# Fifty products of zeros instead of 38 at the head of TensorE's queue in a decoder layer

## The chip, the cores and the metric

The kernel runs on the 8 cores of one Trainium2 chip. Each core computes half of the rows of one batch entry. The time is the device time of the slowest core in microseconds (us); lower is better.

## The reference

One layer of a decoder on x (4 x 256 x 128) with a context of 4 x 1601 x 64, in float32. Cut to what is computed:

```python
x = x + attn(layernorm(x), w_qkv, w_out, head_scales)     # causal, 8 heads of 16, scores + head_scale * geo
x = x + xattn(layernorm(x), ctx, ctx, Wq, bq, Wk, bk, Wv, bv)   # one head of 128 over 1601 keys
x = x + ffn(layernorm(x), ...)   # top 2 of 8 experts (128 -> 512 -> 128, gelu) + a shared one, row-normalised
```

In the self attention `scores = where(tril, q @ k.T / sqrt(16), -inf) + head_scales * geo`, where geo is the product of two projections of q and k on fixed directions of each head. The causal mask is what the first real matmuls of the kernel write.

## The kernel before

Each core has 128 rows of its own and the 128 other rows of its batch entry (for keys and values). All eight cores run the same program, with no exchange between them; whether the other half is visible is data (`seen`, 0 or -1e30). Every engine has its instructions written out by hand, in order, with semaphores between the engines. There is no loop on the device: the Python loops unroll to 364 matmuls in all.

The order at the head of the program, on each engine:

- SyncE starts the transfers: x_in (L287), xT_in, qv_in, cross_in, the context, and the weights of the experts. ScalarE starts key_in (L619).
- VectorE clears the tile `zeros` (L722), then fills constants, waits for x_in, and takes the mean and variance of both halves of x (L729 to L735). Then come geo (L739), and xcT, the centred x (L743), which needs the transposed means.
- GpSimd builds `identb`, the causal half of `masks` and `ident`, and raises the variances to the power -0.5 (rstd, L319).
- ScalarE waits for x_in and fills the second half of `masks` from it (L621), copies wkg out of PSUM (L623), and rstdT (L625).
- TensorE waits for `zeros`, then runs `busy(WARM_START)`: products of a 128x128 bf16 tile of zeros with itself into the bank `prod`, which nothing reads. Each is one matmul and one weight load. Behind them it waits for the causal mask and for `seen`, and writes the masks of heads 0 and 2 into the banks of their scores (L365, `mask(h)`), the transposed means (L374), the masks of heads 4 and 6, the product L380 for the keys, two more products of zeros (L383, recorded as L358), the transposed rstd (L386), q (L392), k (L398), v (L400), and then the scores of the heads (L405), which are added to the masks.

A mask is a matmul of 128x256, so it can't start until GpSimd and ScalarE have written `masks`. After the scores come the softmax, the sums with the values, the cross attention with its 1601 keys, and from about 29 us on the nine experts, whose matmuls (L573 and L588) and gelus alternate.

Lines that the text speaks of: L47 `WARM_START`, L355 to L358 `busy`, L361 the call, L363 to L365 `mask`, L367 and L368 the waits ahead of the first mask, L374, L380, L383, L386, L392, L405. A line of a helper stands for all its calls: L358 is each product of zeros from `busy` (38 + 2), L611 is each copy by ScalarE.

Of the kernel before, what the change touches and what calls it, by code (L numbers as in the profile page):

```python
# [43 lines left out]
SHARE = 0.1  # L44
PEAK_EPS = 1e-6 / SHARE
MASKED = -1.0e30
WARM_START = 38  # L47

WARM_SCORES = 3
W = 2 * D  # L50
# [28 lines left out]
def decoder_half(nc, x_pack, xT, key_pack, qv_pack, cross_pack, ctxT, ffn_pack, down_b, expert_w, out):  # L79
    with ExitStack() as st:  # L80
# [270 lines left out]
        def _(pe):  # L351
# [3 lines left out]
            def busy(n):  # L355

                for _ in range(n):
                    mm(prod[:, 0:P], zeros[:], zeros[:], start=True, stop=True)  # L358

            pe.wait_ge(zeros_ready, 1)  # L360
            busy(WARM_START)  # L361

# [631 lines left out]
```

## Time and profile before

| | us |
|---|---|
| median of 3 runs | 52.39 (52.36 to 52.42) |
| profiled execution | 52.78 |
| its spans, fastest and slowest core | 48.3 and 49.5 |

The span goes from the first to the last instruction of a core. The profiled execution's own time is that of the slowest core with what lies around the span. Engines: PE is TensorE's matmuls, PEld its weight loads, DVE is VectorE, ACT ScalarE, POOL GpSimd. In a timeline a row holds the start in us, the duration of the whole group in us, the engine, the line, the operation with its tiles, and how many instructions are merged (x38). In brackets stands the idle time of the engine ahead of it and what ended that. A matmul's duration includes its way through the array, so that successive ones overlap; the distance between starts tells the clock. The clock of a core in the view of the cores is a mean over its span.

### The profile page before, as it was taken

To read this page: it belongs to the slowest core of one execution; us is meant where nothing else is said; L and a number is where in the kernel's file an instruction comes from. 1 tells how busy PE (TensorE), PEld (TensorE's weight loads), DVE (VectorE), ACT (ScalarE), POOL (GpSimd) and SP (SyncE) were. 2 spreads that over 40 slices of the span, in tenths; PEclk is the share of its full clock that TensorE was granted. 3 is DMA by queue.
4 is the path that set the end of the run, shared out by engine and by line. 5 is a ranking of instruction groups with operands and counts; after the bars stand their busy time and mean duration, and the time that the engine had idled before them with its cause. 6 is when DMAs were issued, how large, how long until landed. Compare 5 with 4: busy or idle time off the path is not lost.

```text
span 49.5 us, 1026 instructions; the slowest of 8 cores (48.3 to 49.5 us)
## 1 busy us (share of the span) xinstructions
PE 44.2 (89%) x364; PEld 38.1 (77%) x364; DVE 28.1 (57%) x96; ACT 26.3 (53%) x86; POOL 5.8 (12%) x19
## 2 busy tenths in 40 slices
PE   1999999999999999999999659999999999999500
PEld 2999897554556899846999539999999999999300
DVE  0938037399999541358969533418999425418430
ACT  0911022599943448619969532599954864771000
POOL 4701810000000004000000040480000000000000
PEclk9999999999999999999999999999999999999999
DMA  0498999989999999998710000000000000000001
GB/s 0 86 291 151 237 241 183 200 299 437 387 371 397 318 298 338 298 273 318 262 71 7 0 0 0 13 7 0 0 0 0 0 0 0 0 0 0 0 0 53
DMA packets 1668, 6.85 MB, mean 138 GB/s; under 512 B 320, under 2 KB 960, under 8 KB 1280
## 3 DMA queue, kind: packets, MB, share of 16 engines
q1 hardware_dynamic: 1520, 6.60, 44.6%
q10 hardware_dynamic: 144, 0.20, 1.1%
q8 instruction: 2, 0.03, 0.3%
q14 instruction: 2, 0.02, 0.1%
HBM read 6.73 MB, written 0.07 MB: 137 GB/s over the span
## 4 chain that ended last, share of the span: by engine, by line
PE 87%; DVE 6%; issue 1%; ACT 1%; DVEq 0%
PE scores L573 17%; PE upper L588 16%; PE upper L358 9%; PE scores L435 6%; PE scores L517 5%; PE scores L453 5%; PE scores L482 4%; PE scores L539 4%; PE upper L527 3%; PE upper L539 2%; PE upper L482 2%; PE scores L365 2%; PE scores L405 1%; PE upper L405 1%; DVE q L750 1%
## 5 line engine op out<-in xcount | busy, mean ns | idle before, releaser
L708 ACT ACTIVATE hid<-scores,ffn_in 128x128 f32<-128x128 f32 x32 | 8.9, 375 | 3.1 <-PE scores L573 3.1
L588 PE MATMUL upper<-expert_in,hid 128*128 128x128 f32 x72 | 9.2, 275 | 0.0
L588 PEld LDWEIGHTS upper<-expert_in,hid 128*128 128x128 f32 x72 | 8.6, 192 | 0.0
L573 PE MATMUL scores<-x3T,expert_in 128*128 128x128 f32 x64 | 8.4, 276 | 0.0
L573 PEld LDWEIGHTS scores<-x3T,expert_in 128*128 128x128 f32 x64 | 7.7, 192 | 0.0
L358 PE MATMUL upper<-zeros 128*128 128x128 bf16 x40 | 4.6, 311 | 1.0 <-DVE zeros L722 1.0
L903 DVE SCALAR_TENSOR_TENSOR acc<-upper,mix,acc 128x128 f32<-128x128 f32 x8 | 2.8, 351 | 4.0 <-PE upper L588 3.9
L358 PEld LDWEIGHTS upper<-zeros 128*128 128x128 bf16 x40 | 4.3, 149 | 1.1 <-DVE zeros L722 1.0
L319 POOL TENSOR_TENSOR rstd<-var_eps,minus_half 128x1 f32<-128x1 f32 (+1 forms) x3 | 1.8, 605 | 24.3 <-ACT squares L616 22.2
L435 PE MATMUL scores<-ident,probs 128*128 128x128 f32 x16 | 3.3, 298 | 0.1
L817 DVE TENSOR_REDUCE run_nmax<-scores 128x1 f32<-128x512 f32 (+2 forms) x4 | 2.2, 572 | 1.5 <-PE scores L517 1.5
L517 PE MATMUL scores<-cT,qx 128*128 128x512 f32 (+2 forms) x8 | 2.9, 499 | 0.0
L435 PEld LDWEIGHTS scores<-ident,probs 128*128 128x128 f32 x16 | 1.6, 141 | 1.5 <-ACT probs L638 1.2
L482 PE MATMUL scores<-wv,cT 65*128 65x129 f32 x18 | 2.7, 275 | 0.0
L899 DVE SCALAR_TENSOR_TENSOR acc<-down_b_in,mix,acc 128x128 f32<-128x128 f32 x7 | 2.5, 352 | 0.2
L453 PE MATMUL scores<-probsT,v 128*32 128x128 f32 x32 | 2.5, 279 | 0.0
L517 PEld LDWEIGHTS scores<-cT,qx 128*128 128x128 f32 x8 | 1.4, 190 | 1.2 <-issue 1.0
L482 PEld LDWEIGHTS scores<-wv,cT 65*128 65x128 f32 x18 | 2.4, 194 | 0.0
L638 ACT ACTIVATE probs<-scores,nmax 128x256 f32<-128x256 f32 x4 | 1.9, 470 | 0.6 <-DVE nmax L770 0.6
L539 PE MATMUL scores<-vx,cprobsT 128*128 128x129 f32 x16 | 2.1, 274 | 0.0
L765 DVE COPY probsT<-scores 128x512 f32<-128x512 f32 x3 | 2.0, 684 | 0.1
L527 PE MATMUL upper<-ident,cprobs 128*128 128x128 f32 (+1 forms) x13 | 2.0, 279 | 0.0
(158 smaller groups left out, 72.8 us busy)
## 6 DMA issues: line engine op xcount, KB each, us to landing
expert_in<-expert_w SPq DMA_DIRECT2D x3, 1536.0 KB, 15.6
down_b_in<-down_b SPq DMA_DIRECT2D x1, 576.0 KB, 20.3
cT<-ctxT SPq DMA_DIRECT2D x1, 400.2 KB, 8.3
cross_in<-cross_pack SPq DMA_DIRECT2D x1, 384.0 KB, 6.8
key_in<-key_pack ACTq DMA_DIRECT2D x1, 192.5 KB, 3.0
qv_in<-qv_pack SPq DMA_DIRECT2D x1, 129.0 KB, 5.0
x_in<-x_pack SPq DMA_DIRECT2D x1, 128.5 KB, 2.8
xT_in<-xT SPq DMA_DIRECT2D x1, 128.0 KB, 3.0
```

The lines of the kernel that those rows point to most:

```text
L358: mm(prod[:, 0:P], zeros[:], zeros[:], start=True, stop=True)
L435: last = tr(bank[:, at + t * P:at + (t + 1) * P], probs[:, ORDER[n], t * P:(t + 1) * P], ident[:])
L453: last = mm(heads_bank[rows, :], head_values(t, h), probsT[:, h, t * P:(t + 1) * P], start=(h % 2 == 0 and t == 0), stop=(h % 2 == 1 and t ...
L482: last = mm(vx_bank[group][0:m, at:at + V], cT[0:KD + 1, j * P:j * P + m], wv[:], start=True, stop=True)
L517: mm(run_scores(i), qx[:], cT[:, lo:hi], start=True, stop=True).then_inc(cscore_filled, 1)
L527: last = tr(bank[0:m, n * P:(n + 1) * P], cprobs[:, j * P:j * P + m], ident[:])
L539: product = mm(bank, cprobsT[0:m, j, :], vx[0:m, j, :], start=(j == first), stop=(j == last))
L573: last = mm(scores[:, at:at + P], up_in(e, i), x3T[:] if e else x3cT[:], start=True, stop=True)
L588: last = mm(bank, hid[:, e % 4, i, :], down_in(e, i), start=(i == 0), stop=(e < E and i == IT - 1))
L708: a.activation(hid[:, e % 4, i, :], scores[:, at:at + P] if e else pre[:, i, :], ACT.Gelu, bias=ff("up_b")[:, e * IT + i:e * IT + i + 1]). ...
L899: link(d.scalar_tensor_tensor(out=acc[:], in0=down_b_in[:, e, :], scalar=mix[:, e:e + 1], in1=so_far, op0=ALU.mult, op1=ALU.add))
L903: last = d.scalar_tensor_tensor(out=acc[:], in0=down_bank[e % 3][:, 0:C], scalar=mix[:, e:e + 1], in1=acc[:], op0=ALU.mult, op1=ALU.add)
```

## The change

One constant: the number of products of zeros ahead of the first mask.

```diff
 MASKED = -1.0e30
-WARM_START = 38
+WARM_START = 50
 
 WARM_SCORES = 3
```

It is used in one place:

```python
            pe.wait_ge(zeros_ready, 1)
            busy(WARM_START)
```

## Rows read from the trace of the kernel before

**Rows 1.** View of the cores: span of each, mean granted TensorE clock

```profile
core 0: 49.0 us, clock 0.994
core 1: 49.5 us, clock 1.000
core 2: 49.2 us, clock 1.000
core 3: 48.9 us, clock 1.000
core 4: 49.2 us, clock 1.000
core 5: 48.7 us, clock 0.993
core 6: 49.3 us, clock 1.000
core 7: 48.3 us, clock 1.000
```

**Rows 2.** The page, part 1: busy us, share of the span, instructions

```profile
PE 44.2 (89%) x364; PEld 38.1 (77%) x364; DVE 28.1 (57%) x96; ACT 26.3 (53%) x86; POOL 5.8 (12%) x19
```

**Rows 3.** Chain of waits, core 1, opening: start us, us, what

```profile
0.99 4.24 PE upper L358 x38
...
7.33 0.39 ACT rstdT L611
7.75 0.61 DVE q L750 x2
8.36 0.41 DVE k L755 x2
8.81 0.71 PE scores L405 x8
```

**Rows 4.** Timeline of core 1, opening, VectorE and TensorE

```profile
3.58 0.49 DVE L729 BATCH_NORM_STATS2 bn<-x_in 128x6 f32<-128x128 f32 x2 [0.73 <-DMA x_in<-x_pack]
...
5.02 0.64 PE L365 MATMUL scores<-masks,identb 128*128 128x256 bf16 x2
...
5.87 0.63 PE L365 MATMUL scores<-masks,identb 128*128 128x256 bf16 x2
...
6.73 0.35 PE L358 MATMUL upper<-zeros 128*128 128x128 bf16 x2
```

**Rows 5.** Timeline of core 7, TensorE from the first mask to the scores

```profile
4.67 0.38 PE L365 MATMUL scores<-masks,identb 128*128 128x256 bf16 x2
...
5.55 0.28 PE L358 MATMUL upper<-zeros 128*128 128x128 bf16 x2
...
7.63 0.71 PE L405 MATMUL scores<-k,q 32*128 32x256 f32 x8
```

**Rows 6.** Timeline of core 6, ScalarE and TensorE, from x_in to the scores

```profile
4.84 0.31 ACT L611 ACTIVATE masks<-x_in 128x128 bf16<-128x128 f32 x1 [2.40 <-DMA x_in<-x_pack]
...
5.30 0.38 PE L365 MATMUL scores<-masks,identb 128*128 128x256 bf16 x2 [0.76 <-ACT masks L611]
...
6.73 0.19 PEld L386 LDWEIGHTS upper<-ident,rstd 128*128 128x128 f32 x2 [0.19 <-POOL rstd L319]
...
8.68 0.71 PE L405 MATMUL scores<-k,q 32*128 32x256 f32 x8
```

**Rows 7.** Core 6, products of zeros from 3.8 us: timeline, and line's durations min/median/max

```profile
3.76 0.78 PE L358 MATMUL upper<-zeros 128*128 128x128 bf16 x11
...
L358 PE MATMUL upper<-zeros x9: 219/219/219, 3.8 to 4.3; 128*128 128x128 bf16 x9
```

**Rows 8.** Timelines of cores 2, 3 and 4, one row each: first scores

```profile
8.51 0.71 PE L405 MATMUL scores<-k,q 32*128 32x256 f32 x8
...
8.22 0.71 PE L405 MATMUL scores<-k,q 32*128 32x256 f32 x8
...
8.52 0.71 PE L405 MATMUL scores<-k,q 32*128 32x256 f32 x8
```

## The prediction

> **What bounds the kernel now.** I read the cores first [rows 1]. The eight spans run from 48.3 to 49.5 us although every core does the same work, so something differs between the cores, and the kernel's time is set by the slowest. The profiled execution took 52.78 us against a slowest span of 49.5 us, so about 3.3 us lie around the span. The median of the runs shown is 52.39 us, 0.39 us (0.7%) below the profiled one. I work out the change as a difference on the profiled spans and add it to the median.
>
> Next the page: TensorE is busy in 89% of the span [rows 2]. In the chain of waits of core 1 the chain is on TensorE from 0.99 us, where the first product of zeros starts, up to 7.33 us, passes once through ScalarE and VectorE (rstdT, q, k) and is back on TensorE at 8.81 us with the first scores [rows 3]. The opening is therefore 8.81 us of a 49.5 us span, and 4.24 us of it are the 38 products that the change touches.
>
> Then I took the timeline of TensorE in each core and looked at when the first scores (L405) start. Core 1 is at 8.81, core 4 at 8.52, core 2 at 8.51, core 3 at 8.22, core 6 at 8.68 and core 7 at 7.63 us [rows 3, 5, 6, 8]. Span less this start is 40.7 us in cores 1, 2, 3, 4 and 7 and 40.6 in core 6 [rows 1, 3, 5, 6, 8]. So behind the scores all cores run alike: the differences of up to 1.2 us between starts pass to the end undiminished, and no wait for a transfer or another engine soaks up any of them. Whatever the change does to the start of the scores, it does to the span.
>
> What makes the starts differ are two things.
>
> First, **TensorE's clock**. In core 1 the first product starts at 0.99 and the first mask at 5.02 us: (5.02 - 0.99) / 38 = 106 ns a product, which is 128 columns at 1.2 GHz [rows 3, 4]. The masks are at that level too, and core 1 leaves it only at about 6.8 us, where the pair of products at 6.73 us starts to go faster [rows 4]. In core 6 eleven products of 219 ns each take 0.78 us from 3.76 us on, so they start (0.78 - 0.219) / 10 = 56 ns apart: 2.4 GHz [rows 7]. So that core had risen by 3.8 us, and the cores rise at moments up to 3 us apart. A core that rises late comes late to the scores: from the first mask to the pair of zeros after the keys' product (L383) core 1 needs 6.73 - 5.02 = 1.71 us, core 7, at 2.4 GHz throughout, 5.55 - 4.67 = 0.88 us [rows 4, 5]. The low clock thus costs 0.83 us in 1.71, or 0.49 us for each microsecond spent in it.
>
> Second, **the landing of x_in**. In core 1 it had landed by 3.58 us, and its first mask waits for nothing but the products ahead of it [rows 4]. In core 6 ScalarE gets to fill the second half of the masks at 4.84 us only, and TensorE sits idle 0.76 us before the first mask at 5.30 us; later, it waits for rstd again at L386 [rows 6]. There the transfer sets the start of the scores, not the number of products.
>
> **The change part by part.** It adds 12 matmuls with their weight loads between the wait for zeros_ready and the wait for causal_ready, and nothing else. No buffer, wait or transfer moves. The products write a bank (prod) that the first real product (L392) overwrites later on the same engine. Behind them on TensorE's queue stand the masks, the transposes of the means (VectorE's xcT waits for them), the product L380 (ScalarE's wkg waits for it) and the transposes of rstd (ScalarE's rstdT): all of these shift together with the products where TensorE is what is late.
>
> The cost of 12 products: at 2.4 GHz 12 x 0.056 = 0.67 us, at 1.2 GHz 12 x 0.106 = 1.27 us. These are the bounds where nothing hides them. Which one applies depends on whether the rise stays where it is in time. TensorE is already busy without a gap from 0.99 us to beyond the rise in core 1, so more products make it no busier there, and I take the rise to stay. Then core 1 runs so: 50 products end at 5.02 + 1.27 = 6.29 us. Of the 0.88 us of work (at full clock) up to the pair of zeros, the 0.5 us from 6.29 to 6.8 get 0.26 done at the low clock, the other 0.62 run at full clock, and the pair starts at 6.8 + 0.62 = 7.42 us instead of 6.73: 0.69 us later. This is the same as 12 products at the full-clock price, as it must be: the slow time up to the rise is full in both kernels, and what is added is paid after it. From there to the scores the waits are of fixed length (rstdT, q, k), so the scores start at 8.81 + 0.69 = 9.50 and the span is 50.2 us.
>
> The other cores by the same rule. Core 7 rises during the products and its x_in is there in time, so it pays 0.67 and ends at 49.0. Core 3 and core 4 rise after the first mask (8.22 and 8.52 us to the scores, against what core 7 needs) and pay the same: 49.6 and 49.9. Core 6 pays nothing: its products ended at 3.76 + 0.78 = 4.54, so the last began at 4.32 and the next unit of work could have begun at 4.37; with 0.67 more that is 5.04, still ahead of 5.30 [rows 6, 7]. Its 49.3 stay. The slowest is core 1 with 50.2, and the kernel's time follows it: **+0.67 us**, from 52.39 to 53.06 us (the profiled execution from 52.78 to about 53.5).
>
> A rule of the Trainium skill bears on the step that the rise stays where it is. The rows show core 6 at 2.4 GHz after some 25 products and core 1 at 1.2 GHz through 38 and eight matmuls more, so no fixed number brings the rise [rows 4, 7]. "TensorE: Matmul & The Clock Gate", Part 1, says that the warm-up is an amount of time and not a number of matmuls, and that it varies from run to run. By that rule, the trace agrees, the sum stays 0.67 us. If it were a number instead, core 1 would rise after its 48th matmul in both kernels, which with products of 106 ns comes at about 6.1 us, 0.7 us sooner, and the sum would be 0.67 - 0.7 x 0.49 = 0.33 us (52.72).
>
> **The rivals.**
>
> A: the added products are hidden by x_in. For it: core 6, the second slowest, has 0.76 us of idle time there and would pay nothing. If in the timed runs a core of this kind is the slowest and none rises later than core 3 does, the other kind ends up at 8.22 + 0.69 = 8.91 us to the scores, against 8.68 before: +0.23 us, 52.62 us; with all x_in late it would be 0. Against it: core 1 with no idle time is slowest here, and core 4, another of its kind, would pass core 6 too.
>
> B: the rise comes later than I assume, and the time-setting core pays for all 12 at 1.2 GHz: +1.27 us, 53.66. For it: the rise varies between cores, and products of zeros may serve it otherwise than masks do. Against: in core 6 it came in the midst of the same products [rows 7].
>
> C, on the other side, faster: a core whose x_in is late like core 6's but that is still at 1.2 GHz runs out of products at 5.04 us and idles until 5.30 us, and the idle time puts off its rise. Twelve more products would bridge it. They would cost 1.27 - 0.26 = 1.01 us beyond the gap; a rise put off costs 0.49 us for each microsecond. So it pays from a postponement of 2.1 us on. Taking for that the whole distance between the earliest and latest rise seen (3.8 to 6.8, 3 us), the gain is 1.47 - 1.01 = 0.46 us: 51.93 us. Against: all eight cores rose by 6.8 us, none with a gap ahead of its rise had it put off, and three runs within 0.06 us speak against an event that hits a time only now and then.
>
> That the change does nothing at all is part of A; it can't fail to add the products.
>
> **How the numbers follow.** The forecast (a core bound by TensorE sets the time, the rise stays) 0.76, 53.06 us, its own range 52.9 to 53.25 by where the latest rise happens to fall. A 0.10, the rise by a number of matmuls 0.03, B 0.06, C 0.05. The range 52.60 to 53.40 holds the forecast, the number rule and the upper half of A; B, C and the lower half of A (0.16 together) lie outside. What a measurement of this kernel can tell from no change is about 0.2%, 0.10 us. Faster by more: C, 0.05. Within it: the lower half of A, 0.05. Slower: the rest, 0.90.
>
> **What would show it.** Right: 52 matmuls at L358; in cores with x_in landed early the first scores 0.67 to 0.7 us later for the same moment of rise; the slowest core's scores at 9.3 to 9.6 us; span less start of scores still 40.7 us; the latest rise still near or below 7 us. A: the slowest core has idle time before its first mask. B: a rise beyond 7.5 us. C: the kernel of before has rises beyond 7 us in the slower of its executions. I would be wrong too if the 40.7 us behind the scores changed, which no row points to.

## The result: 52.04 us, faster, with a longer span

The changed kernel takes 52.04 us (median of 4 runs, 51.94 to 52.20) against 52.40 us before; the ratio is 0.9935 with an interval of 0.9909 to 0.9962. I had predicted 53.06 us, slower. (In all comparisons below, executions more than 1.5% above the fastest of the same kernel are left out of the ratio, but stay in the medians.)

The two halves of the time moved in opposite directions. The cores, changed kernel:

```profile
core 0: 49.4 us, clock 1.000
core 1: 49.9 us, clock 1.000
core 2: 49.3 us, clock 0.998
core 3: 49.5 us, clock 1.000
core 4: 50.4 us, clock 1.000
core 5: 49.0 us, clock 0.998
core 6: 50.0 us, clock 1.000
core 7: 49.1 us, clock 0.995
```

The slowest span grew from 49.5 [rows 1] to 50.4 us. But this profiled execution took 52.20 us, 52.20 - 50.4 = 1.8 us more than its slowest span, where it had been 52.78 - 49.5 = 3.3 us. The other runs of the changed kernel show the same 1.8 us each (slowest spans 50.1 to 50.3 us). So between the two profiled executions the span lost 0.9 us and what lies around the span gave back 1.5 us. The profiled execution of before is a long one: in 18 later runs of the same kernel 2.5 to 3.4 us lie around the slowest span.

The opening, timeline of TensorE in core 4, answering to [rows 4, 5]:

```profile
0.99 5.51 PE L358 MATMUL upper<-zeros 128*128 128x128 bf16 x50 [0.99 <-DVE zeros L722]
6.30 0.54 PE L365 MATMUL scores<-masks,identb 128*128 128x256 bf16 x2
6.67 0.38 PE L374 MATMUL upper<-ident,mean_var 128*128 128x128 f32 x2
...
7.34 0.27 PE L358 MATMUL upper<-zeros 128*128 128x128 bf16 x2
...
9.36 0.71 PE L405 MATMUL scores<-k,q 32*128 32x256 f32 x8
```

Fifty products at (6.30 - 0.99) / 50 = 106 ns, the rise within the first masks, and the scores at 9.36 us, where I had put them (9.3 to 9.6).

What I had not looked at is the row of queue q8, of the kind "instruction", on the page. Kernel before first, then the changed kernel (queue, kind, packets, MB, share of 16 engines):

```profile
q8 instruction: 2, 0.03, 0.3%
```

```profile
q8 instruction: 3, 0.05, 0.4%
```

I take this queue for the one that brings TensorE's program, since only TensorE's instructions were changed and its packets moved: in core 1 the second starts at 31.3 us before and at 26.7 us in the changed kernel. In the kernel before only two packets fall inside the span of core 1. The third comes after it, here in the view of the transfers from 49.5 to 53 us of core 1, whose span ended at 49.5 (the second line has 40 slices, here of 0.0875 us each):

```profile
GB/s 0 0 0 0 0 0 0 0 0 0 0 0 0 0 0 0 0 0 0 0 0 0 0 0 0 187 0 0 0 0 0 0 0 0 0 0 0 0 0 0
DMA packets 1, 0.02 MB, mean 5 GB/s; under 512 B 0, under 2 KB 0, under 8 KB 0
q8 instruction: 1, 0.02, 2.4%
```

Slice 25 is 51.7 us, 2.2 us behind the end of the span. 187 GB/s through one slice is 16.4 KB, and 2.4% of 16 engines' 3.5 us is 1.3 us for the one packet. In cores 3 and 7 it also comes 2.2 us behind the span's end; for the other five cores the trace holds no third packet at all. The same view of the changed kernel, core 0, from 42 to 47 us (slices of 0.125 us):

```profile
GB/s 0 0 0 0 0 0 0 0 0 131 0 0 0 0 0 0 0 0 0 0 0 0 0 0 0 0 0 0 0 0 0 0 0 0 0 0 0 0 0 0
q8 instruction: 1, 0.02, 1.4%
```

The packet is there at 43.2 us, under the last experts, and in core 0 nothing follows the span. So it is in six of the eight cores, at 42.9 to 43.8 us. In core 4 it starts at 48.0 us, and in core 7, whose span ended at 49.1 us, it still comes behind the span, at 50.7 us (slice 13 of 49.5 to 53 us):

```profile
GB/s 0 0 0 0 0 0 0 0 0 0 0 0 0 187 0 0 0 0 0 0 0 0 0 0 0 0 0 0 0 0 0 0 0 0 0 0 0 0 0 0
q8 instruction: 1, 0.02, 1.6%
```

There it begins 1.6 us behind the end of a span that is 1.3 us shorter than the slowest, and the time stays 1.8 us above the slowest span.

### The profile page after: what moved, and what is told of

The parts are those of the page before. It is cut to its first block, busy times and chain, and to the rows that moved or that the text cites. A ratio compares the mean times of both kernels' runs of the same rounds, so it can differ in the third digit from the quotient of the medians.

```text
span 50.4 us, 1050 instructions; the slowest of 8 cores (49.0 to 50.4 us)
## 1 busy us (share of the span) xinstructions
PE 44.8 (89%) x376; PEld 38.8 (77%) x376; DVE 28.1 (56%) x96; ACT 26.3 (52%) x86; POOL 5.8 (12%) x19
## 4 chain that ended last, share of the span: by engine, by line
PE 86%; DVE 6%; issue 1%; ACT 1%; DVEq 0%
PE scores L573 17%; PE upper L588 16%; PE upper L358 11%; PE scores L435 6%; PE scores L517 5%; PE scores L453 4%; PE scores L482 4%; PE scores L539 4%; PE upper L527 3%; PE upper L539 2%; PE upper L482 2%; PE scores L405 1%; PE upper L405 1%; DVE q L750 1%; PE scores L365 1%
## 5 line engine op out<-in xcount | busy, mean ns | idle before, releaser
L358 PE MATMUL upper<-zeros 128*128 128x128 bf16 x52 | 5.8, 310 | 1.0 <-DVE zeros L722 1.0
L358 PEld LDWEIGHTS upper<-zeros 128*128 128x128 bf16 x52 | 5.4, 147 | 1.0 <-DVE zeros L722 1.0
```

## The experiments

Two theories. **Length (L):** the gain lies in when the last 16 KB of TensorE's program are fetched, and what brings it is the number of instructions, not the products' work. A product is two instructions, a weight load and a matmul: the page counts 1026 before and 1050 in the changed kernel. **Clock (C):** my rival C of the prediction, more products ahead of the mask bring the rise forward in cores that would else wait for x_in at the low clock. "Around" below is the time of an execution less its slowest span. Runs e1 to e4, e5 to e8 and e9 to e12 were taken on three different chips, each with the kernel of before beside it (medians 52.37, 52.41 and 52.32 us).

| run | ahead / added behind | instructions | median us | slowest spans | around |
|---|---|---|---|---|---|
| before (beside e1 to e4) | 38 / 0 | 0 | 52.37 | 49.3 to 50.3 | 2.5 to 3.4 |
| before (beside e9 to e12) | 38 / 0 | 0 | 52.32 | 49.1 to 50.0 | 2.1 to 3.2 |
| changed | 50 / 0 | +24 | 52.04 | 50.1 to 50.4 | 1.8 |
| e1 | 38 / 12 | +24 | 51.22 | 49.2 to 49.5 | 1.9 |
| e2 | 38 / 24 waits | +13 on the page | 52.02 | 49.9 to 50.3 | 1.9 |
| e3 | 26 / 0 | -24 | 53.04 | 50.2 to 51.5 | 1.9 to 3.3 |
| e4 | 44 / 0 | +12 | 51.85 | 49.6 to 50.5 | 1.7 to 1.8 |
| e5 | 38, 12 of them wide / 0 | 0 | 53.03 | 49.7 to 50.2, one 55.3 | 2.5 to 3.1 |
| e6 | 26 / 24 | +24 | 52.07 | 49.7 to 50.6 | 1.8 to 1.9 |
| e7 | 38 / 3 | +6 | 51.26 | 49.2 to 49.6 | 1.8 |
| e8 | 34 / 16 | +24 | 51.20 | 49.2 to 49.9 | 1.9 |
| e9 | 38 / 1 | +2 | 51.27 | 49.3 to 49.6 | 1.8 |
| e10 | 38 / 3 in the middle | +6 | 51.37 | 49.4 to 49.6 | 1.7 to 2.1 |
| e11 | 26, 12 of them wide / 0 | -24 | 51.86 | 49.4 to 49.9 | 1.8 to 3.0 |
| e12 | 38 / 24 | +48 | 51.30 | 49.5 to 49.6 | 1.8 |

**e1: twelve products behind the last product.**

```diff
             for e in range(EX):
                 if e + 2 < EX:
                     up(e + 2)
                 down(e)
+            busy(12)
```

> 38 products ahead of the first mask as before, and 12 more behind the last product, where nothing waits for them: the length of TensorE's program is that of the changed kernel, its opening that of the kernel before. Theory L (length: the saving lies behind the span, where the last 16 KB block of TensorE's program is fetched late in the kernel before and early in the changed one): spans of the slowest core 49 to 49.7 us as before, 1.8 us around them as in the changed kernel, 51.3 us (50.9 to 51.6), faster than both kernels. Theory C (clock: the products ahead of the mask bridge a gap and bring the rise of the clock forward): nothing is gained at the end, 52.4 us.

51.22 us (51.11 to 51.42), ratio 0.975 (0.969 to 0.981). The head is that of before and the spans too; around the span it is 1.9 us. The products run where TensorE has nothing left to do (core 3):

```profile
46.07 0.39 PE L593 MATMUL upper<-acc,ident 128*128 128x128 f32 x2
46.29 0.83 PE L358 MATMUL upper<-zeros 128*128 128x128 bf16 x12
```

and the code packet comes at slice 20 of 43 to 47 us (0.1 us each), at 45.0:

```profile
GB/s 0 0 0 0 0 0 0 0 0 0 0 0 0 0 0 0 0 0 0 0 164 0 0 0 0 0 0 0 0 0 0 0 0 0 0 0 0 0 0 0
q8 instruction: 1, 0.02, 1.6%
```

So the gain has nothing to do with the head. Theory C falls as the cause of it.

**e2: 24 waits without work on the array.**

```diff
                 down(e)
+            for _ in range(24):
+                pe.wait_ge(acc_ready, 1)
```

> 38 products, and behind the last product 24 waits on a semaphore that has long been reached: the same 24 instructions more as 12 products with their weight loads, but no work on the array. Theory L: as with 12 products at the end, 51.3 us. Theory C: 52.4 us. If only products at the end help and waits don't, it isn't the length.

52.02 us (9 runs, 51.80 to 52.22), ratio 0.992 (0.988 to 0.995): a miss by 0.7 us, but not at the place the theory speaks of. Around the span it is 1.9 us, as forecast; the spans grew. The run is also not quite the test that was meant: the page counts 1039 instructions, 13 more than before and not 24, as the profile lists only 12 of the waits and one branch. Whether the 24 waits have the length of 12 products is thus not shown. The spans grew as the output's transfer lands later. First e2, then e1, both core 3, transfers from 46 to 52 us (slices of 0.15 us):

```profile
DMA  0000000005000000571100000000000000000000
q8 instruction: 1, 0.02, 1.4%
out<-y SPq DMA_DIRECT2D x1, 64.0 KB, 2.3
```

```profile
DMA  0000000000000000571000000000000000000000
out<-y SPq DMA_DIRECT2D x1, 64.0 KB, 1.6
```

In e2 the code packet starts at slice 9 (47.35 us) and takes 1.4% of 16 x 6 us, 1.3 us; the output is issued at 47.58. It lands after 2.3 instead of 1.6 us. The kept traces say the same from core to core. In eleven cores the packet starts within 0.4 us of the output's issue (all eight of e2, cores 0 and 6 of e4, core 4 of the changed kernel), and there the output lands after 1.9 to 2.5 us; in the 101 other cores of the 14 traces it lands after 1.5 to 1.8 us. No run changes this alone, so that the packet is the cause stays an inference, but a well supported one.

**e3: 26 products ahead.** `WARM_START = 26`.

> 26 products ahead of the mask, 24 instructions fewer than before. Theory L: the opening is 0.3 to 0.67 us shorter (less where x_in sets it), the spans' slowest 48.6 to 49.1 us; the end stays as in the kernel before or worse (about 3.3 us around the span): 51.8 to 52.2 us. Theory C: the gap ahead of the masks is wider, the clock rises later in some cores, 52.6 us or more.

The ratio is 1.001 (0.996 to 1.005), from the five runs of 52.3 to 52.9 us; over all ten the median is 53.04 us. Neither expectation of L held: the slowest spans did not get shorter, but are 50.2 us and more in every run. C's expectation for the clock did hold: in five of the eight cores of the trace the rise came at 8.5 to 10.4 us. The rows of core 7 in the profiled execution (53.26 us) show why:

```profile
0.99 2.96 PE L358 MATMUL upper<-zeros 128*128 128x128 bf16 x26 [0.99 <-DVE zeros L722]
4.59 0.59 PE L365 MATMUL scores<-masks,identb 128*128 128x256 bf16 x2 [0.65 <-ACT masks L611]
...
9.56 1.10 PE L405 MATMUL scores<-k,q 32*128 32x256 f32 x8
10.59 0.61 PE L365 MATMUL upper<-masks,identb 128*128 128x256 bf16 x4
```

TensorE ran out of products at the low clock, idled 0.65 us for x_in, and the rise came only at about 10 us: the eight matmuls of L405 still take 1.10 us instead of the 0.71 of [rows 5]. Span 50.8 us. That is the mechanism of rival C, real for 26 products; at 38 the latest rise in any trace I have is near 7 us. A gap does not always put the rise off, though. Core 0 of the same execution idled 0.68 us and has its scores at full clock:

```profile
4.62 0.47 PE L365 MATMUL scores<-masks,identb 128*128 128x256 bf16 x2 [0.68 <-ACT masks L611]
...
8.01 0.71 PE L405 MATMUL scores<-k,q 32*128 32x256 f32 x8
```

The other part of the miss: around the span it was not "as before or worse" but 1.9 to 2.3 us in the compared runs, which e11 takes up.

**e4: half the change.** `WARM_START = 44`.

> 44 products, half of the change. Theory L: the spans grow by 0.33 us, the end is either that of before (52.7 us) or that of after (51.7 us), no value between, as a block boundary is passed or not. Theory C: about half the gain, 52.2 us.

51.85 us, ratio 0.980 (0.972 to 0.989). Around the span it is 1.7 to 1.8 us, the value of the changed kernel and none between, as L asks. The time scatters from 51.37 to 52.24 us with the slowest span (49.6 to 50.5); in the profiled execution, of 52.12 us, the slowest core is one of the two in which the packet meets the output.

**e5: the columns of 50 products in the instructions of 38.**

```diff
-        zeros = sb("zeros", [P, P], BF16)
+        zeros = sb("zeros", [P, 2 * P], BF16)
...
-            busy(WARM_START)
+            busy(26)
+            busy(12, 2 * P)
```

(`busy` takes the width; the tile's other users read its first half. Clearing the wider tile starts the products at 1.06 instead of 0.99 us.)

> 38 products ahead of the mask, of which the last 12 are 256 columns wide instead of 128: the columns of 50 products in the instructions of 38. It is the change with its work on the array and without its length. Theory L (length): the slowest span is that of the changed kernel, 50.0 to 50.4 us, the stretch around it that of the kernel before, 2.5 to 3.4 us: 53.0 us (52.8 to 53.3), slower than before by what was predicted for the change. Theory C (the longer head itself brings the gain): 52.0 us as in the changed kernel.

53.03 us median, ratio 1.012 (1.005 to 1.019), slower. The four runs are 52.52, 52.74, 53.32 and 58.19 us, and two of them, 52.52 and 52.74, enter the ratio. They lie only 0.1 and 0.3 us above the median of before beside them (52.41), so the sign rests on the interval, and the size is loose. Against the changed kernel, which has the same head and 24 instructions more, every run of e5 is 0.3 us or more longer (52.52 against at most 52.20, with 52.41 and 52.40 before), and all of them have 2.5 us or more around the span. This is what my prediction had in mind: the head of 50 products with the stretch around it unchanged. Core 2, TensorE:

```profile
1.06 5.28 PE L358 MATMUL upper<-zeros 128*128 128x128 bf16 x38 [1.06 <-DVE zeros L723]
6.17 0.38 PE L366 MATMUL scores<-masks,identb 128*128 128x256 bf16 x2
...
9.08 0.71 PE L406 MATMUL scores<-k,q 32*128 32x256 f32 x8
```

And core 1, transfers from 49.5 to 53 us: the code packet is back behind the span, at slice 20, 51.25 us, 2.2 us after the span's end at 49.1:

```profile
GB/s 0 0 0 0 0 0 0 0 0 0 0 0 0 0 0 0 0 0 0 0 187 0 0 0 0 0 0 0 0 0 0 0 0 0 0 0 0 0 0 0
q8 instruction: 1, 0.02, 2.2%
```

So the work of the change lengthens the span, and its length shortens what lies around the span by more.

**e6: 26 ahead, 24 behind.** `WARM_START = 26` and `busy(24)` at the end.

> 26 products ahead of the mask and 24 behind the last product: head of the run with 26 and length of the changed kernel. Theory L: the stretch around the span is 1.9 us in every run; the span of the slowest core is again 50 us or more, as cores whose clock rises only at 8.5 to 10.4 us set it: 52.0 to 52.5 us, slower than 38 ahead and 12 behind (51.22) though its head is shorter. If the late rises of the run with 26 came from elsewhere, 50.9 us.

52.07 us, ratio 0.986 (0.982 to 0.989), as forecast; two of the six slowest spans stayed below the 50 us expected (49.7 and 49.9). Core 7 again, the two effects apart: around the span 1.8 to 1.9 us in every run, and the late rise still there.

```profile
4.87 0.58 PE L365 MATMUL scores<-masks,identb 128*128 128x256 bf16 x2 [0.93 <-ACT masks L612]
...
9.55 0.82 PE L405 MATMUL scores<-k,q 32*128 32x256 f32 x8
```

**e7 and e9: three products behind the last, and one.** `busy(3)` and `busy(1)` at the end.

> 38 products ahead and 3 behind the last: 6 instructions more than before. Theory L with a block boundary: either all of the gain (51.2 us) or none (52.4 us), and where the third block is fetched tells which: near 45 us or beyond 50 us. A gain in proportion to the instructions added (52.1 us) would speak against a boundary.

> 38 products ahead and one behind the last: 2 instructions more than before. Theory L with a boundary just behind the program of before: the third block is fetched near 45 us and the time is 51.2 to 51.3 us. If the boundary lies between 2 and 6 instructions: 52.4 us. A gain in proportion to the instructions (if 6 give 1.15 us, 2 give 0.4): 52.0 us.

51.26 us (ratio 0.976, 0.973 to 0.980) and 51.27 us (51.11 to 51.34; ratio 0.987, 0.979 to 0.996, against runs of before that were themselves as low as 51.59 in that set). Two instructions bring the whole gain at the end: 1.05 us against the median of before in that set (52.32 us), 0.7 us by the ratio, which keeps the shorter runs of before alone. The packet of e9, core 6, comes at slice 24 of 42 to 47 us, at 45.0:

```profile
GB/s 0 0 0 0 0 0 0 0 0 0 0 0 0 0 0 0 0 0 0 0 0 0 0 0 131 0 0 0 0 0 0 0 0 0 0 0 0 0 0 0
q8 instruction: 1, 0.02, 1.2%
```

**e8: 34 ahead, 16 behind.**

> 34 products ahead, 16 behind: the length of the changed kernel, a head 4 products shorter than before. Theory L with the opening as predicted (0.056 us a product): slowest span 49.1 us, 1.9 us around it, 51.0 us. If 34 products already let the rise slip in some cores, 51.5 to 52.3 us.

51.20 us, ratio 0.981 (0.974 to 0.987), no better than e1: the slowest spans are 49.2 to 49.4 us with one of 49.9. The four products taken away should have given 0.22 us, and 51.0 us was expected; the gain did not come. In the profiled execution five of the eight cores, the slowest among them (0.39 us), idle 0.1 to 0.6 us ahead of their first mask, and there fewer products bring nothing.

**e10: three more products in the middle.** `WARM_SCORES = 6` instead of 3 (L410, behind the heads' scores).

> 6 instead of 3 products of zeros behind the scores of the heads, where TensorE waits for the first probabilities anyway: the length of the run with 3 at the end, the place another one. Theory L: the place does not matter, 51.2 to 51.4 us (the 3 products cost 0 to 0.17 us there), the third block near 45 us. If only instructions at the program's end help: 52.4 us.

51.37 us, ratio 0.989 (0.981 to 0.998). For the time the place does not matter. My time for the packet was off: it comes at 43.2 us (core 0), not near 45. As in the changed kernel the second packet had moved forward too, to 26.4 us from 31.0, and in both kernels the added instructions run before it. In core 1, the slowest, the third packet comes behind the span even here, at 50.4 us; that is 1.0 us behind the end and not 2.2, and the execution took 51.23 us, 1.8 us above the span. A packet behind the span is thus no sign of a loss by itself; what differs here is how far behind it starts.

**e11: 24 instructions fewer, the head's columns kept.** As e5 with `busy(14)` and `busy(12, 2 * P)`.

> 26 products ahead of the mask, 12 of them 256 columns wide: the columns of 38 in the instructions of 26, so the opening is that of before and the program 24 instructions shorter. Theory L with one boundary, below which every length is bad: 52.4 us, about 2.9 us around the span. If the length of before is bad only because the program ends close to the boundary of a block (the run with 26 products had 1.9 to 2.1 us around the span in half its runs): 51.2 to 51.9 us.

51.86 us over 10 runs from 51.22 to 52.48, ratio 0.991 (0.985 to 0.997). Around the span it is anything from 1.8 to 3.0 us. In one execution core 1 has its third packet at 44.9 us and core 7 at 51.5 us:

```profile
GB/s 0 0 0 0 0 0 0 0 0 0 0 0 0 0 0 0 0 0 0 0 0 0 0 131 0 0 0 0 0 0 0 0 0 0 0 0 0 0 0 0
q8 instruction: 1, 0.02, 1.3%
```

```profile
GB/s 0 0 0 0 0 0 0 0 0 0 0 0 0 0 0 0 0 0 0 0 0 0 0 187 0 0 0 0 0 0 0 0 0 0 0 0 0 0 0 0
q8 instruction: 1, 0.02, 1.6%
```

(windows of 42 to 47 and of 49.5 to 53 us.) So neither of the two readings holds alone: at the length of before and below it the late fetch strikes in some executions and cores and not in others; from two instructions above it, no run has more than 2.1 us around the span. The kernel of before does this too: in the set of runs beside e9 to e12 its stretch around the span lay between 2.1 and 3.2 us. What decides it from one execution to the next I can't say.

**e12: 24 products behind.** `busy(24)` at the end.

> 38 products ahead and 24 behind the last: 48 instructions more than before. Theory L: as with 3 and with 12, 51.2 us, the third block near 45 us and 1.9 us around the span, as the products end at about 47.5 us, ahead of the output's landing. If each instruction at the end has a price, 51.5 us or more.

51.30 us, ratio 0.987 (0.979 to 0.995), the same as with one product: upward of the length of before it is a threshold, not a price per instruction.

## Why the prediction was wrong, point by point

**The step that failed** stands in its first paragraph: "about 3.3 us lie around the span", and "I work out the change as a difference on the profiled spans and add it to the median". I took what lies around the span as a constant, and gave no reason for it. It went from 3.3 to 1.8 us in the profiled executions, and from 2.1 to 3.4 us in the later runs of before to 1.8 us in all four of the changed kernel. None of my rivals touches it, and neither does my sentence that the change adds 12 matmuls with their loads "and nothing else": it also adds 24 instructions to TensorE's program, and e9 shows that 2 are enough to bring 1 us against the median of before. Evidence was there: 3.3 us around a span is long enough to ask what fills them, and the view of the transfers behind the span of core 1 shows the packet. That the stretch depends on the number of TensorE's instructions is shown by e1, e5, e7 and e9. That the late packet is what makes it long is read from when the packet comes; the traces hold nothing else from behind the span, and no third packet in five of the eight cores of before.

The Trainium skill, "Runtime: NRT & Kernel Launch", section on instruction fetch mechanics, says that the program comes in blocks of 16 KiB or 256 instructions, fetched ahead by the engine's own DMA queue, and that a taken branch outside of what is loaded forces a fetch that the engine waits for. The trace agrees with the block: packets of 16.4 KB on a queue of kind "instruction". That the end of this kernel is such a forced fetch would fit the 2.2 us between the span's end and the packet, which are the same in all three cores of before that show it and in the three of e5. A branch of TensorE stands in the trace of e2 alone, here core 3:

```profile
L80 PEldq COMPARE_BRANCH  x1: 170/170/170, 47.3 to 47.3; - x1
```

There the packet starts 0.1 us behind the branch, and 0.1 to 0.7 us behind it in the eight cores. For the kernel of before no trace shows it, and the cause of the late fetch stays open. The Trainium skill also calls a block's crossing mostly hidden. Here it mostly is in the kernels longer than before, but not where the packet meets the output (e2, core 4 of the changed kernel), and not at the length of before.

**The price of the products** was right in kind and somewhat small for the slowest core: 0.67 us forecast for the slowest span. The changed kernel's slowest spans are 50.1 to 50.4 us against mostly 49.3 to 49.7 before, 0.7 to 0.9 us more. On core 4 the scores came at 9.36 us, and span less start of the scores is 41.0 us, not 40.7. The difference is the output landing 1.9 us after its issue instead of 1.5 to 1.6; cores 0 and 1 keep 40.6 and 40.7 (49.4 - 8.76 and 49.9 - 9.18). "Still 40.7" was thus wrong for core 4. With its length undone (e5) the change costs 1.2% by the ratio, 0.6 us, with the size as loose as said there.

**The rise stays in time**: none came later than about 7 us in any trace with 38 or more products, and the masks' price after it as worked out. The reading by a number of matmuls (+0.33 us) and rival B (+1.27 us) did not happen.

**Rival A**, hidden by x_in: no. With 50 products no core is idle ahead of its first mask.

**Rival C** gave the right sign with the wrong mechanism. It exists at 26 products (e3, e6), not at 38, and nothing of the gain comes from it: e1, e7 and e9 leave the head as it was and gain more. One argument against it was weak: three runs within 0.06 us seemed to rule out an event that hits only now and then, but 18 more runs of before spread over 0.6 us, from 52.14 to 52.76.

## What to carry to other kernels

Compare the time of an execution with its slowest span before adding differences of spans to it. Where that difference is larger than in other variants of the kernel (here 3.3 against 1.8 us), look for packets of the instruction queues behind the span, and for how far behind it they start. One product that nothing reads, placed behind the last one, brought the median here from 52.3 down to 51.3 us (e9), 0.8 us below the changed kernel, and even 24 of them cost nothing there (e12); 24 waits in their place brought less (e2). And a constant that sets a number of instructions is two changes in one; to tell them apart, change the work at a fixed number of instructions (e5) and the number at a fixed work (e9).

## What the hardware showed that I had not expected

One product, two instructions in a program of over a thousand, moves the median by 1 us (e9), and with it a block of code is fetched at 45.0 us (core 6) instead of 51.7 us (core 1 of before). At the length of before, whether the late fetch strikes differs between cores and executions. A code packet that falls together with the output's transfer goes with a later landing, 1.9 to 2.5 instead of 1.5 to 1.8 us (e2, e4 and the changed kernel). And 0.65 us without work ahead of the rise can put it off from at most 7 us to about 10 us, which goes with slowest spans of 50.2 us and more instead of mostly 49.3 to 49.7 (e3); in another core 0.68 us did not.
